# Keys and mixer in one program, tokens by halves, other places for the square root

## The chip, the cores and the metric

The kernel runs on one core of one Trainium2 chip. The metric is the device time of one execution in microseconds (us); less is better. The core's engines are TensorE (PE; its weight loads are PEld), VectorE (DVE), ScalarE (ACT), GpSimd (POOL) and SyncE (SP), which here issues every DMA.

## The reference

One decoder layer on 8 batches of 256 tokens of width 128, and a context of 1601 rows per batch. Three sublayers, each on a layernorm of x and added to x:

```python
def _L0_attn_ref(x, W_in, W_out, dt_bias, A_log, D_skip, norm_weight):   # the mixer
    zxbcdt = x @ W_in                                    # z 256, xs 4x64, Bm 64, Cm 64, dt 4
    dt = jax.nn.softplus(zxbcdt[..., 2 * D_INNER + 2 * N:] + dt_bias)
    decay = jnp.exp(-jnp.exp(A_log) * dt)
    angle = dt[..., None] * inv_freq                     # cos and sin of it rotate 16 pairs of the state
    # scan over 256 steps: h = decay * rot(h) + dt * B (x) xs ; y = h . C
    y = y + D_skip * xs
    y = y * jax.nn.silu(z)
    y = y * lax.rsqrt(jnp.mean(y * y, axis=-1, keepdims=True) + 1e-05) * norm_weight
    return y @ W_out

def _L0_xattn_ref(q, k, v, ...):                         # 16 query heads of 8, one key/value head
    qp, kp, vp = q @ Wq + bq, k @ Wk + bk, v @ Wv + bv
    attn = softmax(qp @ kp.T); return (attn @ vp) @ Wo + bo

def _L0_ffn_ref(x, ...):                                 # 8 experts, the best 2 weighted, and a shared one
```

## The kernel before

The program is written out by hand, engine by engine: each engine gets its list of instructions, and semaphores (`wait_ge`, `then_inc`) tie the lists together. Nothing reorders them, so an engine that waits holds up all that is written behind it. A `nc.Block()` is one such program; at its end every engine waits for all the others. Before the change there are three large blocks.

**Block one, tokens and keys.** SP loads x in two halves, the constants `CST`, `W_in`, then the context, double buffered in `CTX`. VectorE takes moments of all 16 token tiles of 128 tokens (`moments`), ScalarE the root (`deviations`), VectorE normalises (`normalise`). Per batch TensorE transposes the tokens (`turn_xn`) and multiplies by `W_in` (`project`); ScalarE saves z and xs (`keep_projected`), VectorE B, C and dt (`keep_bcd`). Then ten iterations s = 0 to 9 for the keys of 8 batches: 13 transposes of the context (`turn_ctx`), products with the key and value weights (`make_kv`), transposes back (`turn_kv`), read by VectorE (`read_keys`), split into three bfloat16 parts by POOL (`stack_keys`), turned again (`turn_stack`) and saved into `KSall` (`keep_stack`). In between stand the softplus, the sums of decays and the angles of the mixer on VectorE and ScalarE, whose functions need loads of ScalarE's table (`warm` brings them about). At the end ScalarE applies silu to Z (`gate_tokens`).

**Block two, the mixer**, one body per batch of two chunks of 128 tokens. POOL's `mixer(b)` makes the rotated C (its last piece is `c_ready`) and the scaled xs; it may run one body ahead of the others. TensorE's body b: `products(b)`, `turn_y(b-1)`, `state(b)`, `project_y(b-1)`, `turn_b(b+1)`, `turn_c(b+1)` which waits for `c_ready`, `outputs(b)`, `sum_seg(b+1)`. VectorE's: `rotate_b(b+1)`, `mix(b)`, `keep_raw(b-1)`, `make_seg(b+1)`, `gate_y(b)`. ScalarE's: the copies, `make_decays(b+1)`, `square_y(b)`. The RMS norm of the result is done for blocks of four tiles, two batches: VectorE `mean_square(r)`, ScalarE `roots(b)` with the Sqrt table, POOL `scale_block(r)`; then VectorE `variances(r)`, a root, and POOL `normalise_block(r)` for the queries. `SCALES` and `VARIANCES` say after which body these stand. The queries of block 0 are made here, split into parts (`split_queries`, `last_part`), written to DRAM (`part_to_dram`) and read back into `QS[0]`.

**Block three, attention and experts.** 16 passes (batch, half of the heads). Ahead of pass 0, VectorE takes the maxima of its 52 units of scores (L1542; `fill_unit` on TensorE) and of 12 more of pass 1. POOL splits the joined maxima, TensorE turns them, ScalarE saves them, SP's `stack_maxima(0)` brings them into `QR`, and only then may the first `score_rest` of pass 0 run (L1894). In between the queries of blocks 1 to 3 are made.

## Time and profile before

| what | us |
|---|---|
| median of 3 runs | 851.26 (848.53 to 855.12) |
| the profiled execution | 844.45 |
| its span, first to last instruction | 842.6 |
| PE busy | 776.3 |
| DVE busy | 691.4 |
| ACT busy | 567.1 |
| POOL busy | 151.7 |

The profile is of one execution, 1.85 us of which lie around its span. It is 6.8 us shorter than the median of the timed runs, so times are compared as differences. The mean granted TensorE clock was 0.947 of full speed. Over seven tenths of the span, from 238.3 us on, are the passes, the experts and the output.

### The profile page before, as it was taken

How to read it: one execution, taken by the hardware profiler on the slowest of the kernel's cores; microseconds unless marked ns; L12 is line 12 of the kernel's file. 1: busy time of each engine (PE TensorE's matmuls, PEld its weight loads, DVE VectorE, ACT ScalarE, POOL GpSimd, SP SyncE). 2: the span in 40 equal slices, each digit the busy share in tenths (PEclk: the TensorE clock that was granted, in tenths of full speed). 3: DMA queues.
4: the chain of work that ended last, by engine and by line, in shares of the span. 5: the costliest groups of instructions: out<-in, count | busy, mean ns of one | idle time of the engine just before them, and what ended most of it. 6: DMA issues, size and time to landing. Idle time of an engine off the chain costs nothing.

```text
span 842.6 us, 15953 instructions
## 1 busy us (share of the span) xinstructions
PE 776.3 (92%) x5892; PEld 318.1 (38%) x5892; DVE 691.4 (82%) x1374; ACT 567.1 (67%) x1136; POOL 151.7 (18%) x296
## 2 busy tenths in 40 slices
PE   3886598877989999999999999999999999999997
PEld 2554376651223333333333333333333333333545
DVE  5366598748989999999999999999999999654663
ACT  2655445542258888888888888888888888876130
POOL 2044588649210000000000000000000000000000
PEclk9999799975579999999999999999999999999999
DMA  6143000011100000000000000000000000000000
GB/s 183 50 146 87 1 2 2 1 41 34 40 10 16 1 19 2 15 19 1 17 18 1 17 16 4 15 7 13 15 2 18 16 2 2 3 1 1 14 12 26
DMA packets 19916, 18.70 MB, mean 22 GB/s; under 512 B 6904, under 2 KB 16128, under 8 KB 19840
## 3 DMA queue, kind: packets, MB, share of 16 engines
q1 hardware_dynamic: 19840, 17.70, 7.3%
q8 instruction: 47, 0.77, 0.4%
q14 instruction: 29, 0.24, 0.1%
HBM read 14.46 MB, written 2.62 MB: 20 GB/s over the span
## 4 chain that ended last, share of the span: by engine, by line
PE 73%; DVE 2%; SPq 1%; DMA 0%; ACT 0%; issue 0%; POOL 0%; DVEq 0%
PE PS L1903 24%; PE PS L1894 15%; PE PS L1883 14%; PE PS L1855 9%; PE PS L1993 2%; PE PS L1971 2%; PE PS L1973 2%; PE PS L1914 1%; DVE XS L1542 1%; SPq L1340 1%; PE PS L1843 1%; PE PS L1859 1%; PE PS L1983 1%; PE PS L1932 0%; PE PS L1950 0%; DVE st L1527 0%
## 5 line engine op out<-in xcount | busy, mean ns | idle before, releaser
L1542 DVE TENSOR_REDUCE XS<-PS 128x1 f32<-128x512 f32 (+1 forms) x832 | 499.1, 662 | 27.9 <-PE PS L1855 25.9
L1472 ACT ACTIVATE Z<-PS 128x512 f32<-128x512 f32 x832 | 429.6, 602 | 84.2 <-PE PS L1894 81.8
L1855 PE MATMUL PS<-KSall,SCR 64*128 64x512 bf16 x768 | 263.1, 401 | 5.6 <-DVE XS L1542 5.6
L1894 PE MATMUL PS<-SCR,XS 64*128 64x512 bf16 x832 | 230.4, 378 | 2.9 <-DMA SCR<-XS 2.9
L1883 PE MATMUL PS<-SCR,KSall 64*128 64x512 bf16 x832 | 233.1, 381 | 0.0
L1903 PE MATMUL PS<-Z,Vall 128*32 128x512 f32 x1664 | 221.6, 605 | 0.6 <-ACT Z L1472 0.6
L1883 PEld LDWEIGHTS PS<-SCR,KSall 64*128 64x128 bf16 x832 | 58.3, 94 | 169.8 <-ACT Z L1472 142.6
L1855 PEld LDWEIGHTS PS<-KSall,SCR 64*128 64x128 bf16 x768 | 58.2, 94 | 91.7 <-DVE XS L1542 68.1
L1894 PEld LDWEIGHTS PS<-SCR,XS 64*128 64x128 bf16 x832 | 59.9, 95 | 49.0 <-DMA SCR<-XS 3.4
L1783 POOL TENSOR_TENSOR ONall<-XS 128x32 f32<-128x32 f32 x64 | 13.4, 241 | 331.9 <-PE PS L1894 284.4
L1903 PEld LDWEIGHTS PS<-Z,Vall 128*32 128x32 f32 x1664 | 32.7, 108 | 49.1 <-ACT Z L1472 38.8
L1481 ACT ACTIVATE Z<-PS 128x512 f32<-128x512 f32 x20 | 11.9, 596 | 36.7 <-PE PS L1971 36.6
L1768 POOL CAST XS<-XS 128x16 bf16<-128x16 f32 x16 | 3.2, 198 | 182.0 <-DVE XS L1548 182.0
L930 ACT ACTIVATE SCR<-PS 128x512 f32<-128x512 f32 x16 | 9.6, 597 | 24.5 <-PE PS L1149 24.5
L1971 PE MATMUL PS<-SCR,WG 128*128 128x512 f32 x40 | 21.9, 629 | 0.0
L351 ACT ACT_TABLE_LOAD x16 | 20.5, 1283 | 1.8 <-PEq L321 1.6
L1973 PE MATMUL PS<-SCR,WU 128*128 128x512 f32 x40 | 20.4, 592 | 0.0
L721 PE MATMUL PS<-CST,SCR 128*128 128x128 f32 x104 | 15.8, 297 | 3.9 <-DVE SCR L592 3.9
L1207 PE MATMUL PS<-Wout,SCR 128*128 128x128 f32 x64 | 10.2, 310 | 9.8 <-ACT SCR L956 9.6
L709 PE MATMUL PS<-Win,SCR 128*128 128x512 f32 x32 | 17.5, 630 | 0.5 <-ACT SCR L491 0.5
L1148 PE MATMUL PS<-SCR,CST 128*128 128x512 f32 x32 | 17.6, 634 | 0.0
L733 PE MATMUL PS<-SCR,WkvS 128*32 128x512 f32 x64 | 9.6, 668 | 8.2 <-ACT SCR L503 7.5
(252 smaller groups left out, 790.5 us busy)
## 6 DMA issues: line engine op xcount, KB each, us to landing
...
SCR<-XS SPq DMA_DIRECT2D x32, 6.0 KB
```

What stands on the lines that cost most here:

```text
L351: nc.scalar.activation(warmth[:, k:k + 1], eps[:, :], function)
L709: nc.tensor.matmul(bank(ZX[c]), xnT[b % 2][:, c, :], Win[:, 0:2 * DI], start=True, stop=True)
L1148: nc.tensor.matmul(bank(SEG + c), mask_gt, SR[c].rearrange("p h t -> p (h t)"), start=True, stop=False)
L1472: nc.scalar.activation(PB[(p * KT + kt) % PBUFS][:, j, :], bank(fill_bank(n)), ACT.Exp).then_inc(fill_taken, 1)
L1542: nc.vector.tensor_reduce(out, of, axis=AX.X, op=ALU.max, negate=True).then_inc(unit_taken, 1)
L1855: last = nc.tensor.matmul(bank(slot), Q[:, qt * P:(qt + 1) * P], K[:, s * 512:(s + 1) * 512], start=True, stop=True)
L1883: nc.tensor.matmul(bank(fill_bank(n)), KSall[rows, p // 2, kt * P:(kt + 1) * P], QS[p % QBUFS][rows, j // 2 * 512:(j // 2 + 1) * 512], sta ...
L1894: nc.tensor.matmul(bank(fill_bank(n)), KSR[p // 2 % 2][rows, kt * P:(kt + 1) * P], QR[p % QBUFS][rows, j // 2 * 512:(j // 2 + 1) * 512], s ...
L1903: last = nc.tensor.matmul(PS[32 * j:32 * j + 32, ACC, :], Vall[:, p // 2, kt, :], PB[(p * KT + kt) % PBUFS][:, j, :], start=kt == 0, stop= ...
L1971: nc.tensor.matmul(bank(GATE[i % 2]), WG[:, k * P:(k + 1) * P], X3T[:, tokens(q)], start=True, stop=True).then_inc(gate_made, 1)
L1973: nc.tensor.matmul(bank(UP[i % 2]), WU[:, k * P:(k + 1) * P], X3T[:, tokens(q)], start=True, stop=True).then_inc(up_made, 1)
L1993: last = nc.tensor.matmul(bank(DOWN)[:, t * D:(t + 1) * D], Hb[q % 2][:, k, t * P:(t + 1) * P], WD[:, k, :], start=k == 0, stop=k == HT - 1)
```

## The change

- Blocks one and two become one block. The tiles `KVT`, `KF`, `KR`, `KST` move behind the mixer's tiles in the scratch memory, and the mixer's PSUM banks are numbered anew, so that both can be alive at once.
- Tokens by halves: x's first half, the identity and `W_in` are loaded first; moments, root (ScalarE) and normalisation of the first half go ahead of the second half, whose root is made on VectorE by Newton steps (`newton_roots`: 11 short instructions). The casts of constants move behind `keep_bcd(2)`.
- The silu of z is applied as z leaves PSUM (`keep_projected`); `gate_tokens` is gone.
- The keys' iterations go one stage deeper: `make_kv(s-1)`, `turn_kv(s-2)`, `turn_stack(s-3)`. The angles are spread over iterations 3 to 7, the sines stand at s = 8.
- The keys' last `stack_keys(7)`, `turn_stack(7)`, `keep_stack(7)` stand among the mixer's first instructions.
- `SCALES` goes from {2, 4, 6} to {3, 5, 7}, `VARIANCES` from {4, 6} to {4, 7}. POOL's `scale_block(0)` stays after `mixer(4)` and `normalise_block(0)` after `mixer(6)`; `scale_block(1)` goes behind `mixer(7)`, `last_part(0)` behind `scale_block(2)`, `normalise_block(1)` into block three.
- In block three the constant fills of `QR` and `KSR` move from POOL (memset) to ScalarE (`set_rests`), `turn_normed` and `make_queries` of blocks 1 and 2 stand later among the units, and SP's `stack_maxima(0)` goes ahead of the 24 writes of queries of blocks 2 and 3.

```diff
-    step = Steps(eng, steps, k, NORM_STEPS)
-    for n in range(NT):
-        if arrived and n % (NT // 2) == 0:
-            eng.wait_ge(arrived[n // (NT // 2)], 16)
-        last = eng.bn_stats(BS[:, n, :], X[:, n, :])
+    step = Steps(eng, steps, h, NORM_STEPS)
+    tiles = range(h * NT // 2, (h + 1) * NT // 2)
...
+def newton_roots(eng, step, val, inv, err, i32):
+
+    ALU = mybir.AluOpType
+    step(eng.tensor_scalar(inv.bitcast(i32), val.bitcast(i32), 1, None, ALU.logical_shift_right))
+    step(eng.tensor_scalar(inv.bitcast(i32), inv.bitcast(i32), -1.0, RSQRT_SEED, ALU.mult, ALU.add))
+    for k in range(3):
+        step(eng.scalar_tensor_tensor(err, inv, -0.5, val, ALU.mult, ALU.mult))
+        step(eng.tensor_tensor(err, err, inv, ALU.mult))
+        step(eng.scalar_tensor_tensor(inv, err, 1.5, inv, ALU.add, ALU.mult))
...
-            SCALES = {2: 0, 4: 1, 6: 2}
-            VARIANCES = {4: 0, 6: 1}
+            SCALES = {3: 0, 5: 1, 7: 2}
+            VARIANCES = {4: 0, 7: 1}
...
+                plain(0, 0)
+                stack_keys(B - 1)
+                pool.wait_ge(trig_made, 1)
+                pool.wait_ge(mid_act, 4)
                 for b in range(B):
+                    if b:
+                        plain(b, b % 2)
                     mixer(b, b % 2)
                     if b == 4:
                         scale_block(0)
                     if b == 6:
                         normalise_block(0)
-                        scale_block(1)
+                scale_block(1)
                 split_queries(0)
-                normalise_block(1)
+                scale_block(2)
                 last_part(0)
-                scale_block(2)
...
+                    nc.scalar.activation(Z[:, n, :], bank(ZX[c])[:, 0:DI], ACT.Silu)
...
+                moments(dve, norms, 0, X, BS, MV, st, x_in)
+                normalise_quarter(0)
+                normalise_quarter(1)
+                moments(dve, norms, 1, X, BS, MV, st, x_in)
+                later = slice(NT // 2, NT)
+                newton_roots(dve, Steps(dve, S_("later_roots")), st[:, 0, later], st[:, 2, later], st[:, 1, later], i32)
...
+                for s in range(B + 2):
+                    if s == 3:
+                        sum_decays()
+                    if s < B:
+                        for q in range(4):
+                            turn_ctx(s, q)
+                    if 1 <= s <= B:
+                        make_kv(s - 1)
+                    if 2 <= s <= B + 1:
+                        turn_kv(s - 2)
+                    if 3 <= s < B + 2:
+                        turn_stack(s - 3)
...
                 load_queries(1)
-                queries_to_dram(1)
-                sp.wait_ge(q_in_dram[1], per_block)
                 load_queries(2)
-                sp.wait_ge(rests_set, 2)
+                sp.wait_ge(rests_set, 3)
                 load_rests(0)
                 load_rests(1)
                 for p in range(QBUFS):
                     load_rest_queries(p)
+                queries_to_dram(1)
+                sp.wait_ge(q_in_dram[1], per_block)
+                stack_maxima(0)
                 for r in blocks[2:]:
                     queries_to_dram(r)
                 for r in blocks[2:]:
                     sp.wait_ge(q_in_dram[r], per_block)
-                stack_maxima(0)
```

**The keys' end on TensorE.** Before: L721 is `turn_ctx`, L740 `turn_kv`, L733 `make_kv`, L754 `turn_stack`, L1128 and L1139 the mixer's `turn_b(0)` and `turn_c(0)`.

```order
L754 MATMUL PS<-identb,SCR 64x128 x26
L721 MATMUL PS<-CST,SCR 128x128 x13
L740 MATMUL PS<-CST,SCR 128x128 x4
L733 MATMUL PS<-SCR,WkvS 32x512 x4
L754 MATMUL PS<-identb,SCR 64x128 x26
L740 MATMUL PS<-CST,SCR 128x128 x4
L754 MATMUL PS<-identb,SCR 64x128 x52
L373 UNCONDITIONAL_BRANCH
L1114 UNCONDITIONAL_BRANCH
L1128 MATMUL PS<-CST,SCR 128x128 x4
L1139 MATMUL PS<-CST,SCR 128x128 x4
```

After, with L1078, L1098, L1091, L1114 in their places, L1146 and L1157 for the mixer's turns, L1166 and L1167 for `sum_seg(0)`:

```order
L1091 MATMUL PS<-SCR,WkvS 32x512 x4
L1098 MATMUL PS<-CST,SCR 128x128 x4
L1114 MATMUL PS<-identb,SCR 64x128 x26
L1098 MATMUL PS<-CST,SCR 128x128 x4
L1114 MATMUL PS<-identb,SCR 64x128 x26
L1146 MATMUL PS<-CST,SCR 128x128 x4
L1157 MATMUL PS<-CST,SCR 128x128 x4
L1166 MATMUL PS<-SCR,CST 128x512
L1167 MATMUL PS<-bigb,identb 128x512
L1166 MATMUL PS<-SCR,CST 128x512
L1167 MATMUL PS<-bigb,identb 128x512
L1114 MATMUL PS<-identb,SCR 64x128 x26
```

The block's end is gone, and the last `turn_stack` moved behind the mixer's first turns and sums.

**ScalarE in the mixer.** The end of body 2 and the start of body 3 before: L948 and L949 are `square_y`, L981 is the root of `roots`, L956 the copy of `save_yt`.

```order
L948 ACTIVATE SCR<-SCR 128x256
L949 ACTIVATE SCR<-SCR 128x256
L351 ACT_TABLE_LOAD
L351 ACTIVATE warmth<-eps 128x1
L981 ACTIVATE rs<-rs 128x4
L351 ACT_TABLE_LOAD
L351 ACTIVATE warmth<-eps 128x1
L956 COPY SCR<-PS 128x512
```

After, from `square_y(2)` (L732, L733) to the root (L764):

```order
L732 ACTIVATE SCR<-SCR 128x256
L733 ACTIVATE SCR<-SCR 128x256
L740 COPY SCR<-PS 128x512
L723 COPY SCR<-PS 64x2x64
L724 COPY SCR<-PS 64x2x64
L725 COPY SCR<-PS 128x256
L704 COPY SCR<-PS 128x512
L709 COPY SCR<-PS 128x512
L714 ACTIVATE SCR<-PS 128x512 x2
L732 ACTIVATE SCR<-SCR 128x256
L733 ACTIVATE SCR<-SCR 128x256
L362 ACT_TABLE_LOAD
```

The table load and the root that follows it stand behind the whole body 3.

**POOL at the mixer's end.** Before: L882 and L885 are `scale_block`, L891 `normalise_block`, L896 `split_queries(0)`, L900 `last_part(0)`; the first row is the end of `mixer(7)`.

```order
L875 TENSOR_TENSOR SCR<-SCR,EC 128x256
L896 TENSOR_TENSOR ONall<-ONall 128x512
L891 TENSOR_SCALAR SCR<-X,MV,st 128x128 x4
L900 TENSOR_TENSOR ONall<-ONall 128x512
L882 TENSOR_SCALAR SCR<-SCR,rs 128x128 x4
L885 TENSOR_TENSOR X<-X,SCR 128x512
```

After, in the same order of names L582, L589 and L592 (`scale_block`), L603, L607:

```order
L582 TENSOR_TENSOR SCR<-SCR,EC 128x256
L589 TENSOR_SCALAR SCR<-SCR,rs 128x128 x4
L592 TENSOR_TENSOR X<-X,SCR 128x512
L603 TENSOR_TENSOR ONall<-ONall 128x512
L589 TENSOR_SCALAR SCR<-SCR,rs 128x128 x4
L592 TENSOR_TENSOR X<-X,SCR 128x512
L607 TENSOR_TENSOR ONall<-ONall 128x512
```

`last_part(0)` moved behind the second `scale_block`, and its first one ahead of the split.

## Rows read from the trace of the kernel before

**Rows 1.** Windows: width; PE, PEld, DVE, ACT, POOL busy; granted clock; DMA share, GB/s.

```profile
34.40:91.20 56.80, 36.85 (x414) 24.75 (x413) 33.11 (x89) 35.07 (x55) 21.30 (x32) 0.92 0.33 106
91.20:187.00 95.80, 78.41 (x582) 60.17 (x583) 72.79 (x135) 47.22 (x115) 71.17 (x93) 0.89 0.03 8
187.00:238.30 51.30, 42.44 (x98) 10.14 (x99) 44.41 (x88) 9.89 (x18) 27.77 (x31) 0.50 0.15 38
```

**Rows 2.** Timeline up to the keys: start, us, engine, line, work, [idle before].

```profile
5.92 3.38 DVE L128 BATCH_NORM_STATS2 BS<-X 128x6 f32<-128x128 f32 x16 [5.92 <-DMA X<-in_x]
...
11.67 4.17 DVE L152 TENSOR_SCALAR SCR<-X,MV,st 128x128 f32<-128x128 f32 x16
...
17.95 1.02 PE L709 MATMUL PS<-Win,SCR 128*128 128x512 f32 x2
...
34.44 1.47 PE L721 MATMUL PS<-CST,SCR 128*128 128x128 f32 x12
```

**Rows 3.** VectorE steps on tile `st`: ns least, median, most.

```profile
L1592 DVE TENSOR_TENSOR st<-st x12: 161/163/164, 736.0 to 787.2; 128x4 f32<-128x4 f32 x12
```

**Rows 4.** Timeline of the keys' end: two TensorE waits, the mixer's start.

```profile
70.92 0.30 PE L721 MATMUL PS<-CST,SCR 128*128 128x128 f32 x1 [3.16 <-DVE SCR L592]
...
80.15 1.06 PE L733 MATMUL PS<-SCR,WkvS 128*32 128x512 f32 x8 [2.77 <-ACT SCR L503]
...
91.28 0.64 DVE L821 TENSOR_TENSOR SCR<-TRIG,BCD 128x256 f32<-128x256 f32 x1 [3.60 <-PEq L373]
```

**Rows 5.** Timeline of VectorE in the mixer: `mix` of batches 0 and 3 to 7.

```profile
101.51 1.29 DVE L1041 TENSOR_TENSOR SCR<-SCR,PS 128x512 f32<-128x512 f32 x2 [2.23 <-PE PS L1160]
...
128.76 1.28 DVE L1041 TENSOR_TENSOR SCR<-SCR,PS 128x512 f32<-128x512 f32 x2
...
140.47 1.29 DVE L1041 TENSOR_TENSOR SCR<-SCR,PS 128x512 f32<-128x512 f32 x2
...
151.05 1.28 DVE L1041 TENSOR_TENSOR SCR<-SCR,PS 128x512 f32<-128x512 f32 x2
...
162.89 1.28 DVE L1041 TENSOR_TENSOR SCR<-SCR,PS 128x512 f32<-128x512 f32 x2
...
172.02 1.29 DVE L1041 TENSOR_TENSOR SCR<-SCR,PS 128x512 f32<-128x512 f32 x2 [1.12 <-PE PS L1160]
```

**Rows 6.** Timeline round two visits to the square root in the mixer.

```profile
127.54 1.28 ACT L351 ACT_TABLE_LOAD   x1
...
128.95 0.19 ACT L981 ACTIVATE rs<-rs 128x4 f32<-128x4 f32 x1
...
129.44 2.36 POOL L882 TENSOR_SCALAR SCR<-SCR,rs 128x128 f32<-128x128 f32 x4
...
133.09 0.40 POOL L861 COPY SCR<-BCD 128x256 f32<-128x256 f32 x1
...
141.55 0.60 PE L1139 MATMUL PS<-CST,SCR 128*128 128x128 f32 x4
...
150.75 3.28 POOL L891 TENSOR_SCALAR SCR<-X,MV,st 128x128 f32<-128x128 f32 x4 [2.39 <-ACT st L978]
```

**Rows 7.** Timeline of the mixer's end and the attention's first instruction.

```profile
177.69 1.15 POOL L900 TENSOR_TENSOR ONall<-ONall 128x512 bf16<-128x512 f32 x1
...
182.57 2.35 SPq L850 DMA_DIRECT2D SCR<-q_parts  x6
...
187.00 1.09 PE L1837 MATMUL PS<-CST,SCR 128*128 128x128 f32 x4 [0.99 <-PEq L787]
```

**Rows 8.** Timeline of the first maxima and the start of pass 0.

```profile
198.93 2.89 DVE L1527 TENSOR_SCALAR st<-MV 128x4 f32<-128x4 f32 x1
...
234.61 0.63 PE L1883 MATMUL PS<-SCR,KSall 64*128 64x512 bf16 x1
...
235.44 1.58 SPq L1376 DMA_DIRECT2D SCR<-XS  x2
...
238.30 0.61 PE L1894 MATMUL PS<-SCR,XS 64*128 64x512 bf16 x1 [2.88 <-DMA SCR<-XS]
```

More of the change, by code:

```diff
@@ L113 @@
 NORM_STEPS = 3
-GATE_AT = (0, 4, 10, 16)
 QUARTERS = 4
@@ L574, in _ @@
+                body(0, 0, first=True)
+                for b in range(1, B - 1):
+                    body(b, b % 2)
+                    if b == B - 2:
+                        first_part(0)
+                    if b in SCALES:
+                        roots(b)
+                        warm(ACT.Exp)
+                second_part(0)
+                save_yt(B - 2)
+                save_state(B - 1)
+                roots(B - 1)
+                square_y(B - 1)
+                save_yt(B - 1)
             @block.vector
@@ new lines, in turn_ctx @@
+                def turn_ctx(b, q):
+                    if q == 0:
+                        pe.wait_ge(ctx_in[b % 2], 32 * (b // 2 + 1))
+                    after(pe, ctxT_saved[q], b)
+                    if q == 3 and b == 0:
+                        pe.wait_ge(bcd_saved[1], B)
+                    for t in range(CTX_TILES[q]):
+                        last = nc.tensor.transpose(bank(CTXB[q])[:, t * P:(t + 1) * P], CTX[b % 2][:, 4 * q + t, :], ident)
+                    last.then_inc(ctx_turned[q], 1)
```

756 lines of the change are left out of this document (372 added, 384 removed).

## The prediction

> **What bounds the kernel now.** I read the share of each engine first, then the chain that ended last, then windows by stage, then the timeline of each stage that the change touches. From 238.3 us on TensorE is nearly always busy and the change leaves that code alone, so only the first 238.3 us can move. They are three stages [rows 1]. In the keys (56.8 us) no engine is full: TensorE is busy for 36.9 us, ScalarE for 35.1, VectorE for 33.1; the rest is waits such as 3.16 us for VectorE and 2.77 us for ScalarE, and 91.28 us is where the mixer begins, after a last wait of 3.6 us for the end of the block [rows 4]. In the mixer (95.8 us) VectorE and POOL are both busy for over 70 us: each body is a ring through all engines, 9 us without a disturbance, up to 11.8 with one [rows 5]. In the first maxima (51.3 us) VectorE's 64 reductions set the pace; the start of pass 0 then waits for SP [rows 8].
>
> **The change part by part.** Times are of the profiled execution (842.6 us of span and 1.85 around it).
>
> *Tokens by halves.* VectorE begins at 5.92 us. For all tiles statistics take 3.38 us and normalising 4.17 [rows 2]. For half of them the first quarter is ready at about 5.9 + 1.7 (half of 3.38) + 1.2 (aggregates and roots, estimated from the 2.4 us between statistics and normalising) + 1.0 (a quarter of 4.17) = 9.9 us, against 11.67 + 1.0 = 12.7, so TensorE could begin 2.8 us earlier. But behind its half VectorE now does the second quarter (1.0), the second half's statistics (2.6) and 11 Newton steps of 0.16 us [rows 3] plus their hand-over, 0.21 each: 2.3. Only at 15.8 us does it reach `keep_bcd`, for which the second batch's projection waits. That starts at 16.1 instead of 17.95 [rows 2]; the loop behind it keeps its pace, TensorE being full in it, and the keys start at 32.6 instead of 34.44: **1.8 us earlier**. The bound below is 0 (a slower load, a low clock longer), above it 2.8. The silu in `keep_projected` replaces a copy of the same shape on an engine that waits in this loop: nothing.
>
> *Keys.* One stage deeper, nothing that TensorE does in iteration s needs what another engine makes in the same iteration. I walked the ten iterations through with the durations of this trace. The first three remain bound by ScalarE's two table loads and by `sum_decays`, which stands ahead of iteration 3 and waits for the softplus: 11.9 us. Iterations 3 to 7 take 4.2 each, where VectorE's angles and POOL's `stack_keys`, which slow each other, set the pace (21 us). The drain takes 8.5, since `keep_stack(5)` stands behind the sines and a table load. The mixer's first instruction is then 41.4 us after the start of the keys instead of 56.8 [rows 1]. The bounds are 37 (TensorE's busy time, no waits) and 50 (half of the waits stay); I take 41.4, which leaves 4.5 us of waiting.
>
> *The first batch beside the drain.* From the mixer's first instruction to `mix(0)` it was 101.51 - 91.28 = 10.2 us [rows 4, 5]. Now `turn_stack(7)`, ScalarE's save of it, `scale_wout` and `rotate_b(1)` stand between, in one chain: 14.1. So `mix(0)` comes at 32.6 + 41.4 + 14.1 = 88.1 instead of 101.5: **13.4 us earlier**, with 10 to 17 as the ends.
>
> *The mixer.* Here I part from what the edit suggests. POOL runs one body ahead: `mixer(4)` is done when `mix(3)` begins. `scale_block(0)` stands behind it, with 3.65 us of work, and behind that `mixer(5)`, whose `c_ready` TensorE needs early in body 4 [rows 6]. Before, the root came after body 2, at 129.1 us, just when POOL asked for it at 129.44: no wait. With `SCALES` at 3 the root comes a body later, 1.5 us after `mix(4)` begins, while POOL's instruction has not moved. POOL idles for a whole body; with M the start of `mix(4)` it scales from M + 1.5 to M + 5.2 and makes C(5) until M + 10.1 (4.9 us, estimated: before, `mixer(5)`'s first copy at 133.09 and `turn_c(5)` at 141.55 leave it 8.5 at most), where `turn_c(5)` began at M + 1.1 before (141.55 against 140.47). Behind `turn_c` follow outputs, gate, variances and rotation, 9.5 us before (141.55 to 151.05); with VectorE rested I take 8.0, so `mix(5)` is at M + 18.1 instead of M + 10.6. Queued behind POOL's wait are `mixer(5)` and, on TensorE behind `turn_c(5)`, `outputs(4)`, for which VectorE waits too. The same happens at body 6: `normalise_block(0)` stands behind `mixer(6)`. Before, it waited 2.39 us for the root, until 150.75, 0.3 us ahead of `mix(5)` [rows 6]. Now the root comes 1.7 us after `mix(6)`; 3.2 of normalising and 4.9 of C(7) put `turn_c(7)` 9.8 us behind `mix(6)`; without variances or rotation 7.1 more (estimated) lead to `mix(7)`: 16.9 instead of 9.1 [rows 5]. What goes: each table visit on ScalarE cost its neighbouring bodies about 2 us and now lies under the waits. By intervals between calls of `mix`: 0 to 3, 27.3 to 26.3 (`mean_square` leaves body 2); 3 to 4, 11.7 to 9.7; 4 to 5, 10.6 to 18.1; 5 to 6, 11.8 to 9.8; 6 to 7, 9.1 to 16.9. That is 70.5 to 80.8: **10.3 us later**. Ends: 5 earlier (the waits cost nothing) and 16 later (a low clock on top).
>
> A visit is 1.28 us of load and 0.13 until the root runs [rows 6]. The Trainium skill, ScalarE: Activation LUTs, section What ACT_TABLE_LOAD costs, adds a drain of 1.38 us to each load, 2.66 in all; here the instruction behind a load begins at once, so the trace does not agree. By the page both waits would be 1.2 us longer and the forecast 848.7.
>
> *The mixer's end.* `mix(7)` to the next block was 187.0 - 172.0 = 15.0 us. `last_part(0)` was at 177.69, 5.7 behind `mix(7)`. Now it stands behind `scale_block(2)`, which waits for the root in body 7: start at 10.7, end at 11.9. SP's writes and their landing (3.7: from 178.84 to 182.57) and the issues of `QS[0]` (2.35) follow it [rows 7]: SP reaches the block's end 18.1 us behind `mix(7)`. The end waits for SP: **3.1 us later** (2 to 5). `variances(1)`, 1.7 us on VectorE, lies beside the last projection: nothing.
>
> *First maxima.* VectorE's 0.17 us instruction that took 2.89 beside POOL's memsets [rows 8] gives back 2.7; turning the later queries among the units costs 0.4 and the late `QS[0]` 0.3. ScalarE's fills, some 6.7 us, lie ahead of `save_normed(1)`, asked for only about 8 us into the block: nothing, up to 1 if not. `stack_maxima(0)` no longer waits for SP's writes until 235.44; TensorE, though, has its units to fill first and reaches pass 0 at 234.61, and the joining product can run from 235.3 instead of 238.30 [rows 8]: 3.0. The 24 writes go beside pass 0, whose next need of SP is 25 us off. Sum **5.0 us earlier** (3 to 6).
>
> Together: -13.4 + 10.3 + 3.1 - 5.0 = -5.0. Own time 844.45 to 839.4; against the median 851.26 to **846.3 us**.
>
> **The rivals.**
>
> *B, POOL's waits cost nothing.* If C(5) and C(7) come in time after all, the mixer keeps 10.6 and 9.1 for its two bodies and takes 65.5 instead of 80.8: 831.0 us. For it: POOL had slack in other bodies. Against: POOL was busy for 71 of 96 us [rows 1], so its slack is some 3 us a body, and the wait is 9.
>
> *C, the keys gain more, or the stalled bodies catch up.* With POOL silent VectorE's rotations run alone, and the drain is overlapped better: 16 instead of 13.4 and 7 instead of 10.3 give 840.4, somewhat less if both go further.
>
> *D, slower.* TensorE's clock falls in the two waits. In the maxima, where it idles often, it was granted 0.50 of full speed, the lower of its two levels (1.2 of 2.4 GHz), and 0.92 and 0.89 in keys and mixer [rows 1]. At the low level the matmuls behind each `turn_c`, some 6 us, would take about 3 us more in each of bodies 4 to 7: 12 us, 858.3. It decides from 1.3 us a body on. For it: `turn_c(5)` is preceded by 4 us without work. Against: outside the waits TensorE is busy for 8 of 9 us. The Trainium skill, TensorE: Matmul & The Clock Gate, section What's actually happening, says that an idle TensorE falls to 1.2 GHz and a busy one returns to 2.4; rows 1 bear the two levels out, and by the rule D takes at least part of its price.
>
> *E, the keys don't shrink as said.* If POOL and VectorE hold each other up so that the keys keep half of their waits, the first 13.4 are 6: 853.7.
>
> **How the numbers follow.** Forecast 846.3, own range 842 to 851: 0.55. B 0.10, C 0.17, D 0.11, E 0.07. The range 836 to 857 leaves out B and the ends of C and D, under 0.2. A measurement of this kernel tells about 1% (8.5 us) from no change. Faster by over 1% (under 842.7) is B, most of C and an edge of the forecast: 0.28. Slower by over 1% (above 859.8) is a part of D: 0.05. Within it: 0.67.
>
> **What the profile after would show.** Right: the keys begin near 32.6, `mix(0)` near 88; POOL idle for about 9 us ahead of `scale_block(0)` and again ahead of `normalise_block(0)`, released by ScalarE's root; two intervals of 17 to 18 us between calls of `mix`; SP last at the mixer's end; no long VectorE step beside memsets; pass 0's first joining product 46 us behind the block's start. Wrong: no idle time of POOL there (B), a granted clock near 0.5 from body 4 on (D), or `mix(0)` later than 95 (E).

## The result: 0.6% faster, as far apart as forecast, by stages of other sizes

The median of the changed kernel is 844.51 us (841.75 to 848.80, 20 runs), that of the kernel before, run beside it, 848.57 us (844.83 to 855.12, 20 runs). The two medians are 4.1 us apart. The ratio, estimated over all runs, is 0.9942, with a 95% interval of 0.9923 to 0.9961: 4.9 us less (3.3 to 6.5). The forecast was 846.3 against 851.26, a ratio of 0.9942 and 5.0 us less, with "within 1%" as the likeliest case.

The two profiled executions hardly differ: own times 844.45 and 844.17 us, spans 842.6 and 842.4. That of before lies below all 20 timed runs of its kernel, whose median is 4 us higher. Still, they show where the time moved. I cut each at four marks: the first `mix`, the last `mix`, the first load of the third program, the first `score_rest` of pass 0. Before, the third program's first load is this row of SyncE's timeline; the other marks of before are in [rows 5, 8]:

```profile
186.97 2.50 SPq L1360 DMA_DIRECT2D SCR<-q_parts  x6
```

The rows of after that carry the marks, from the timelines of VectorE, GpSimd, SyncE and TensorE (start us, us, engine, line, work):

```profile
78.44 0.49 DVE L445 TENSOR_TENSOR SCR<-TRIG,BCD 128x256 f32<-128x256 f32 x1
...
91.68 1.28 DVE L956 TENSOR_TENSOR SCR<-SCR,PS 128x512 f32<-128x512 f32 x2
```

```profile
117.63 1.28 DVE L956 TENSOR_TENSOR SCR<-SCR,PS 128x512 f32<-128x512 f32 x2
...
125.43 1.29 DVE L956 TENSOR_TENSOR SCR<-SCR,PS 128x512 f32<-128x512 f32 x2 [0.49 <-PE PS L1178]
...
147.34 1.28 DVE L956 TENSOR_TENSOR SCR<-SCR,PS 128x512 f32<-128x512 f32 x2
...
155.57 1.28 DVE L956 TENSOR_TENSOR SCR<-SCR,PS 128x512 f32<-128x512 f32 x2 [0.49 <-PE PS L1178]
...
172.54 0.69 DVE L956 TENSOR_TENSOR SCR<-SCR,PS 128x512 f32<-128x512 f32 x1 [2.64 <-PE PS L1178]
```

```profile
182.50 1.15 POOL L607 TENSOR_TENSOR ONall<-ONall 128x512 bf16<-128x512 f32 x1
...
187.38 2.35 SPq L520 DMA_DIRECT2D SCR<-q_parts  x6
190.13 4.93 SPq L1395 DMA_DIRECT2D SCR<-q_parts  x12
...
191.76 0.17 DVE L1573 TENSOR_SCALAR st<-MV 128x4 f32<-128x4 f32 x1
```

```profile
233.37 1.59 SPq L1411 DMA_DIRECT2D SCR<-XS  x2
...
236.53 0.63 PE L1933 MATMUL PS<-SCR,XS 64*128 64x512 bf16 x1
```

| stretch, us | before | after | difference | forecast |
|---|---|---|---|---|
| start to the first `mix` | 101.5 | 91.7 | -9.8 | -13.4 |
| first to last `mix` | 70.5 | 80.9 | +10.4 | +10.3 |
| last `mix` to the third program | 14.9 | 17.6 | +2.6 | +3.1 |
| from there to the first `score_rest` | 51.3 | 46.4 | -4.9 | -5.0 |
| behind it | 604.3 | 605.9 | +1.6 | 0 |

The differences are taken ahead of rounding.

The last line needs a look, since the change leaves that code alone. The windows of the last 22 us (width; busy time of PE, PEld, DVE, ACT, POOL; granted clock; DMA share, GB/s), first of after, then of a kernel of the experiments below (e5), whose work there is the same:

```profile
820.40:842.40 22.00, 16.52 (x92) 13.11 (x90) 6.20 (x10) 1.19 (x2) 0.00 (x0) 0.84 0.08 25
```

```profile
815.90:837.90 22.00, 16.62 (x102) 11.52 (x100) 7.93 (x13) 1.79 (x3) 0.00 (x0) 1.00 0.09 25
```

The clock granted in this stretch was 0.84 in the profile of after, 0.92 in that of before (820.6 to 842.6), 1.00 in that of e5. It shows most in the last forty matmuls of the program, which take 7.40, 6.22 and 4.70 us. The stretches behind the first `score_rest` last 605.9, 604.3 and 602.9 us. Over all thirteen profiles of this study they last 602.8 to 605.9. So 1.6 us between two profiles say nothing of the change. The stages ahead of it gained 1.8 us in sum, less than the 4.9 us of the timed runs. The time to the first `mix` scatters too: after and seven kernels that differ from it only behind that point reached it between 89.6 and 93.8 us. The mixer repeats to 1.4 us where its code is the same, the end to 1.0, the maxima to 0.1, and the experiments are read by these.

**The mixer.** Two intervals between calls of `mix` carry the loss, 125.43 to 147.34 (21.9 us) and 155.57 to 172.54 (17.0), against 10.6 and 9.1 before [rows 5]. The timeline of GpSimd in after (the bracket is its idle time and what ended it):

```profile
127.45 2.35 POOL L589 TENSOR_SCALAR SCR<-SCR,rs 128x128 f32<-128x128 f32 x4 [11.25 <-ACT rs L764]
...
131.09 0.40 POOL L565 COPY SCR<-BCD 128x256 f32<-128x256 f32 x1
...
136.06 0.61 POOL L577 TENSOR_TENSOR SCR<-SCR,EC 128x256 f32<-128x256 f32 x1 [0.18 <-POOL SCR L448]
...
157.59 3.12 POOL L598 TENSOR_SCALAR SCR<-X,MV,st 128x128 f32<-128x128 f32 x4 [12.04 <-ACT st L762]
```

and of TensorE in the first of the two intervals:

```profile
129.48 1.13 PE L1225 MATMUL PS<-Wout,SCR 128*128 128x128 f32 x8 [2.88 <-ACT SCR L740]
131.63 1.09 PE L1146 MATMUL PS<-CST,SCR 128*128 128x128 f32 x4 [1.02 <-POOL SCR L565]
136.82 1.09 PE L1157 MATMUL PS<-CST,SCR 128*128 128x128 f32 x4 [4.10 <-POOL SCR L577]
```

GpSimd idles for 11.25 us ahead of `scale_block(0)` and for 12.04 ahead of `normalise_block(0)`, both until ScalarE's root. Before, it had the root when it came at 129.44 and waited 2.39 us for the second [rows 6]. C(5) is ready at 136.7 us and TensorE idles for 4.10 us for it. What the forecast put into a rival is there as well: after the idle time TensorE's four transposes take 1.09 us at L1157 (0.60 before, at L1139, [rows 6]). The windows of after:

```profile
131.00:136.00 5.00, 1.09 (x4) 0.72 (x4) 3.03 (x5) 0.58 (x1) 4.17 (x7) 0.50 0.00 2
136.00:142.00 6.00, 5.18 (x25) 5.21 (x26) 0.00 (x0) 0.58 (x1) 5.04 (x9) 0.50 0.00 0
142.00:147.00 5.00, 5.00 (x27) 2.56 (x26) 4.59 (x15) 2.10 (x6) 2.91 (x4) 0.77 0.00 2
160.00:165.00 5.00, 4.23 (x25) 3.79 (x26) 0.00 (x0) 1.48 (x4) 4.10 (x8) 0.53 0.00 0
```

The granted clock is 0.50 from 131 to 142 us, the lower level (1.2 GHz). It falls again in the second wait, to 0.53 from 160 to 165 us, but there it has risen when C(7) is ready: `turn_c(7)` begins at 165.42 us, with C(7) made at 165.27, and the clock from 165 us on is 1.00.

**The keys.** From 32.8 us, when the keys start, to the mixer's first instruction at 78.44 it takes 45.6 us (56.8 before, [rows 1]; forecast 41.4). The timeline of TensorE:

```profile
40.01 1.64 PE L1078 MATMUL PS<-CST,SCR 128*128 128x128 f32 x13 [2.58 <-DMA SCR<-in_ctx]
...
45.72 1.12 PE L1124 MATMUL PS<-DT,CST 128*128 128x64 f32 x4 [2.49 <-DVE DT L889]
46.63 2.98 PE L1078 MATMUL PS<-CST,SCR 128*128 128x128 f32 x13
...
53.16 1.64 PE L1078 MATMUL PS<-CST,SCR 128*128 128x128 f32 x13
...
69.44 1.06 PE L1091 MATMUL PS<-SCR,WkvS 128*32 128x512 f32 x8
...
76.43 1.60 PE L1114 MATMUL PS<-identb,SCR 128*64 128x128 bf16 x26 [1.99 <-ACT KSall L665]
...
87.32 0.92 PE L1114 MATMUL PS<-identb,SCR 128*64 128x128 bf16 x26
89.61 1.16 PE L1178 MATMUL PS<-SCR 64*128 64x128 f32 x16 [1.37 <-ACT KSall L665]
```

**The end of the mixer and the first maxima.** SyncE is last at the end of the block, as forecast: `last_part(0)` at 182.50 us (177.69 before), the loads of `QS[0]` at 187.38 (182.57 before, [rows 7]). In the third program VectorE's step at L1573 takes 0.17 us, where its like took 2.89 [rows 8], and pass 0's first joining product begins at 236.53 instead of 238.30 [rows 8], 46.4 us behind the start of its program instead of 51.3.

### The profile page after: what moved, and what is told of

Read it like the earlier page. It is cut to its first block, busy times and chain, and to the rows that moved or that the text cites. A ratio compares the mean times of both kernels' runs of the same rounds, so it can differ in the third digit from the quotient of the medians.

```text
span 842.4 us, 15954 instructions
## 1 busy us (share of the span) xinstructions
PE 779.9 (93%) x5892; PEld 321.0 (38%) x5892; DVE 683.2 (81%) x1386; ACT 569.2 (68%) x1140; POOL 141.6 (17%) x289
## 4 chain that ended last, share of the span: by engine, by line
PE 74%; DVE 2%; POOL 1%; issue 0%; ACT 0%; DVEq 0%; POOLq 0%
PE PS L1942 24%; PE PS L1933 15%; PE PS L1922 14%; PE PS L1894 9%; PE PS L2032 3%; PE PS L2010 2%; PE PS L2012 2%; PE PS L1953 1%; DVE XS L1588 1%; PE PS L1882 1%; PE PS L1898 1%; PE PS L2022 1%; PE PS L1971 0%; PE PS L1989 0%; PE PS L1876 0%; POOL SCR L1844 0%
## 5 line engine op out<-in xcount | busy, mean ns | idle before, releaser
L1527 ACT ACTIVATE Z<-PS 128x512 f32<-128x512 f32 x20 | 11.9, 596 | 36.7 <-PE PS L2010 36.6
L2010 PE MATMUL PS<-SCR,WG 128*128 128x512 f32 x40 | 21.9, 629 | 0.0
L1068 PE MATMUL PS<-Win,SCR 128*128 128x512 f32 x32 | 17.7, 636 | 1.2 <-DVE BCD L838 0.7
L1166 PE MATMUL PS<-SCR,CST 128*128 128x512 f32 x32 | 18.7, 670 | 0.0
L1078 PE MATMUL PS<-CST,SCR 128*128 128x128 f32 x104 | 14.4, 294 | 3.0 <-DMA SCR<-in_ctx 2.6
L978 DVE COPY rs<-SCR 128x2 f32<-128x2 f32 x8 | 2.0, 252 | 18.5 <-PE PS L1225 18.4
L1710 DVE TENSOR_TENSOR X<-X,PS 128x512 f32<-128x512 f32 x4 | 2.8, 688 | 17.4 <-PE PS L2032 17.4
```

The source lines that it names most:

```text
L1068: nc.tensor.matmul(bank(ZX[c]), xnT[b % 2][:, c, :], Win[:, 0:2 * DI], start=True, stop=True)
L1166: nc.tensor.matmul(bank(SEG + c), mask_gt, SR[c].rearrange("p h t -> p (h t)"), start=True, stop=False)
L2010: nc.tensor.matmul(bank(GATE[i % 2]), WG[:, k * P:(k + 1) * P], X3T[:, tokens(q)], start=True, stop=True).then_inc(gate_made, 1)
```

## Experiments

Eleven kernels ran. "Mixer" is the time from the first to the last `mix`, "end" from there to the third program, "maxima" from there to the first `score_rest`; all from the profiles. The ratio is to the kernel before, run beside each.

| kernel | first `mix` | mixer | end | maxima | ratio (95%) |
|---|---|---|---|---|---|
| before | 101.5 | 70.5 | 14.9 | 51.3 | 1 |
| after | 91.7 | 80.9 | 17.6 | 46.4 | 0.9942 (0.9923 to 0.9961) |
| e1, roots back | 91.7 | 74.2 | 17.6 | 46.4 | 0.9822 (0.9780 to 0.9864) |
| e2, before with late roots | 102.9 | 89.4 | 15.1 | 49.6 | 1.0208 (1.0163 to 1.0254) |
| e3, last part first | 92.3 | 81.3 | 13.1 | 46.4 | 0.9851 (0.9812 to 0.9889) |
| e4, keys drained first | 93.3 | 81.3 | 18.6 | 46.4 | 0.9896 (0.9854 to 0.9938) |
| e5, TensorE kept busy | 91.2 | 79.7 | 17.7 | 46.4 | 0.9902 (0.9870 to 0.9934) |
| e6, rests on GpSimd | 93.8 | 80.8 | 17.6 | 46.4 | 0.9954 (0.9928 to 0.9981) |
| e7, stack late | 91.9 | 82.2 | 17.6 | 49.7 | 0.9978 (0.9957 to 0.9998) |
| e8, roots in bodies 3, 5 | 91.1 | 77.9 | 18.3 | 46.4 | 0.9887 (0.9858 to 0.9916) |
| e9, drain reordered | 86.9 | 80.8 | 17.6 | 46.4 | 0.9868 (0.9839 to 0.9898) |
| e10, roots in bodies 2, 4 | 89.6 | 65.2 | 17.6 | 46.4 | 0.9742 (0.9712 to 0.9771) |
| e11, e10, e9 and e3 together | 87.5 | 63.9 | 13.1 | 46.4 | 0.9626 (0.9597 to 0.9655) |

e1 to e4 share their runs of the kernel before, and so do e5 to e8 and e9 to e11.

### e1: the roots of the changed kernel put back

```diff
-            SCALES = {3: 0, 5: 1, 7: 2}
+            SCALES = {2: 0, 4: 1, 7: 2}
```

> The changed kernel with its three square roots after bodies 2, 4 and 7 instead of 3, 5 and 7; nothing else differs. Theory P (GpSimd waits a whole body for a root, twice, and holds back the next batch's c_ready): both idle stretches of GpSimd (11.25 us ahead of scale_block(0), 12.04 us ahead of normalise_block(0)) shrink to under 3 us, the time from the first to the last mix falls from 80.9 us to 69 to 72 us, and the whole from 844.5 to 833 to 836 us, a ratio to the kernel before of about 0.983. Rival B (those waits are cover only; what they hold back would be late anyway): mix to mix stays within 2 us of 80.9 and the time within 1 us of 844.5. Rival G (gained in the mixer, given back at its end, because the last root and scale_block(2) then come last): mix to mix 70, but the next block starts no more than 5 us earlier, time 840.

Measured: mixer 74.2 us, time 836.84 us, ratio 0.9822. GpSimd's two idle times are 2.4 us each. Theory P holds in the two waits, and rival B falls. The 6.7 us of the mixer were all kept at the third program (183.47 against 190.13 us), so rival G falls too. But 74.2 is above the 69 to 72 expected, and the time just above the 833 to 836. The intervals are 8.6, 8.6, 9.1, 15.3, 11.7, 11.9, 9.1: the fourth has 3.6 us more than in before. Both kernels have the same event there: ScalarE's two table loads hold back its copy for `project_y(2)`. The row of e1 from TensorE's timeline:

```profile
120.92 2.05 PE L1225 MATMUL PS<-Wout,SCR 128*128 128x128 f32 x8 [3.22 <-ACT SCR L740]
```

In before the same eight products came behind an idle time of nearly the same length:

```profile
131.27 1.13 PE L1207 MATMUL PS<-Wout,SCR 128*128 128x128 f32 x8 [2.88 <-ACT SCR L956]
```

They took 1.13 us there and 2.05 here, and the matmuls behind them are slow until about 131 us. The window of e1 from there on, with a granted clock of 0.53 (0.97 ahead of it, 1.00 behind):

```profile
120.90:131.00 10.10, 10.03 (x39) 8.73 (x41) 5.63 (x8) 1.95 (x6) 7.79 (x11) 0.53 0.00 0
```

So nearly the same idle time of TensorE left the interval at 11.7 us in one kernel and went with 15.3 in the other. That the low clock makes the difference is read from these rows; no run here fed TensorE at this place.

### e2: the same fault put into the kernel before

```diff
-            SCALES = {2: 0, 4: 1, 6: 2}
-            VARIANCES = {4: 0, 6: 1}
+            SCALES = {3: 0, 5: 1, 6: 2}
+            VARIANCES = {5: 0, 6: 1}
```

> The kernel before, with the roots of its first two groups after bodies 3 and 5 instead of 2 and 4 (the third stays after body 6), and the first variances in body 5 instead of 4. Theory P: the two waits of GpSimd appear in a kernel that has nothing else of the change, mix to mix grows from 70.5 us to 79 to 85 us, and the time from 848.6 to 857 to 863 us (ratio 1.010 to 1.017). Rival B: within 1 us of 848.6. Rival O (the waits cost only together with the new order of the mixer's first batch): under 3 us.

Measured: mixer 89.4 us, 869.15 us, ratio 1.0208: 18.9 us in the mixer, more than any theory said, and rivals B and O fall. GpSimd, from its timeline:

```profile
139.35 2.36 POOL L882 TENSOR_SCALAR SCR<-SCR,rs 128x128 f32<-128x128 f32 x4 [8.94 <-ACT rs L981]
...
168.84 3.14 POOL L891 TENSOR_SCALAR SCR<-X,MV,st 128x128 f32<-128x128 f32 x4 [11.91 <-ACT st L978]
171.95 2.36 POOL L882 TENSOR_SCALAR SCR<-SCR,rs 128x128 f32<-128x128 f32 x4
```

The second wait is dearer here than in after: 24.3 us between the last two calls of `mix` against 17.0. This kernel's `scale_block(1)`, 3.65 us of work, stands behind `normalise_block(0)` and ahead of `mixer(7)`, and `turn_c(7)` comes 13.4 us behind `mix(6)` where it came 9.9 behind it in after. The other 3.8 us lie behind `turn_c(7)` (10.9 us to `mix(7)` instead of 7.1), where TensorE now works at the low clock. Its row and window in e2:

```profile
181.38 1.09 PE L1139 MATMUL PS<-CST,SCR 128*128 128x128 f32 x4 [4.61 <-POOL SCR L870]
```

```profile
182.00:187.00 5.00, 5.00 (x24) 4.86 (x23) 0.27 (x1) 0.59 (x1) 0.84 (x2) 0.50 0.00 0
```

So the price of a wait depends on what is queued behind it, and the changed kernel had moved that piece out of the way. That the clock makes the rest of the difference is read from the rows and not tested.

### e3: last_part(0) ahead of scale_block(2)

```diff
-                scale_block(2)
                 last_part(0)
+                scale_block(2)
```

> The changed kernel with last_part(0) ahead of scale_block(2) on GpSimd, the two lines exchanged, nothing else. Theory Q (the last of the three copies of the first queries, made 10.0 us behind the last mix, sets when SyncE's loads land and so the end of the block): last_part(0) runs at about 176 instead of 182.5 us, the next block starts 2.5 to 3.5 us earlier, time 841 to 842 us. Rival: GpSimd's scale_block(2) and VectorE's last copy (184.94 us) set the end anyway, gain under 1 us. Rival: the block ends earlier, but the first score of the passes waits for something that did not move, gain in the block and none at the passes.

Measured: `last_part(0)` at 176.40 us, the end 13.1 us instead of 17.6, 839.53 us. Theory Q holds and both rivals fall; the gain is 4.5 us where 2.5 to 3.5 were expected, and it is all there at the first `score_rest` (the maxima take 46.4 us as ever). The ratio says 7.7 us against after, with an interval of some 4 to 11; the rows account for 4.5.

### e4: the overlap alone taken out

```diff
@@ TensorE
+                turn_stack(B - 1)
+                pe.wait_ge(v_saved, B)
+                ...
                 turn_b(0, 0)
                 turn_c(0, 0)
                 for c in range(CH):
                     sum_seg(0, c)
-                turn_stack(B - 1)
-                ...
@@ VectorE
+                keep_stack(B - 1)
+                scale_wout()
                 rotate_b(0, 0)
@@ ScalarE
-                ahead(0, 0)
                 keep_stack(B - 1)
+                ahead(0, 0)
```

> The changed kernel with the last batch of keys finished ahead of the mixer's first batch: turn_stack(7), its two copies and the scaling of the output weights come before rotate_b(0), turn_b(0) and the first copy of ahead(0,0); one program still, no barrier. It takes the overlap alone out of the change. Theory V (the overlap hides most of the drain): the first mix comes 4 to 7 us later than 91.7 us, since the drain of the last batch (from 78 to about 82 us) then stands ahead of the 13.2 us of the mixer's first batch, and the time rises by as much, to 849 to 851. Rival W (the first mix waits for the stack of the last batch and its copies in the changed kernel too, at 87 to 89 us, so the overlap is worth little): the first mix moves by less than 2 us and the time by less than 2 us; it may even come earlier.

Measured: first `mix` at 93.3 us, 1.7 later than in after, within the 89.6 to 93.8 of kernels whose code is the same up to there; 844.25 us, ratio 0.9896, so no time was lost either. The scatter lies mostly ahead of the drain. From TensorE's `make_kv(7)` to the first `mix` it is 23.2 us in e4, and 22.2 to 23.9 in after and the seven kernels like it. Rival W holds: the mixer's first batch beside the drain is worth under 2 us, and perhaps nothing.

e4 is one program still, so the block's end itself, with its wait of 3.6 us [rows 4], was not put back. The 9.8 us of this part are 1.6 from the tokens and 11.2 from the keys up to the mixer's first instruction (56.8 to 45.6), less 3.0 that the first batch takes longer (13.2 instead of 10.2), as it now holds the end of the keys' work. How the 11.2 us divide among the deeper loop, the block's end and the work moved elsewhere is not shown: no run takes them apart.

### e5: TensorE kept busy through the first wait

```diff
+                def fill(n):
+                    for _ in range(n):
+                        nc.tensor.transpose(bank(C_TURN)[:, 0:P], ident, ident)
...
+                    if b == 4:
+                        fill(9)
                     if not first:
                         project_y(b - 1)
+                    if b == 4:
+                        fill(3)
```

and `fill(14)` in `turn_c(5)` ahead of its wait for `c_ready`.

> The changed kernel with 26 transposes of the identity added on TensorE in body 4, into the bank of C_TURN that nothing reads then: 9 ahead of project_y(3), 3 ahead of turn_b(5), 14 ahead of the wait for c_ready in turn_c(5), a little less than the 2.88, 1.02 and 4.10 us for which TensorE is idle there in the changed kernel. Their results are overwritten and used by nothing. GpSimd's wait for the root stays as it is. Theory K (the wait costs twice: GpSimd comes late, and TensorE, idle meanwhile, then runs at a granted clock of 0.50 from 131 to about 144 us): with TensorE kept busy the clock stays at 1.00, mix(4) to mix(5) takes 18 to 19 us instead of 21.9, and the time falls by 3 to 4 us against the changed kernel. Rival L (the lateness is GpSimd's alone, the low clock falls in idle time): within 1 us of 21.9. Rival M (the clock falls in spite of the transposes): 22 us or more, since they then take twice their time.

Measured: the windows of e5 beside those of after above:

```profile
131.00:136.00 5.00, 4.37 (x26) 3.76 (x24) 3.26 (x5) 0.64 (x2) 4.46 (x6) 0.66 0.00 2
136.00:142.00 6.00, 4.29 (x28) 3.50 (x30) 1.36 (x2) 0.92 (x2) 5.00 (x9) 1.00 0.00 0
142.00:147.00 5.00, 4.26 (x41) 2.87 (x38) 4.76 (x16) 3.24 (x10) 3.55 (x5) 1.00 0.01 2
```

The clock still fell for part of the first window (0.66), but it is 1.00 from 136 us on, and TensorE goes from `turn_c(5)` to the products of batch 5 in 5.0 us (137.66 to 142.63) where after needs 8.5 (136.82 to 145.35). Yet the interval shrinks only from 21.9 to 20.6 us. The other five kernels with this code (e3, e4, e6, e7, e9) take 21.8 to 21.9, so the 1.3 us are real, but few. Theory K has the mechanism and not the price: 3.5 us of TensorE's time bring 1.3. Rival L, within 1 us of 21.9, is nearly as close, and rival M falls. The rows of VectorE in e5 say why:

```profile
140.61 0.69 DVE L968 TENSOR_TENSOR SCR<-SCR,PS 128x512 f32<-128x512 f32 x1 [5.66 <-PE PS L1213]
...
142.36 0.86 DVE L993 BATCH_NORM_STATS2 BS<-X 128x6 f32<-128x128 f32 x4
...
144.03 0.74 DVE L445 TENSOR_TENSOR SCR<-TRIG,BCD 128x256 f32<-128x256 f32 x1
144.80 1.15 DVE L446 TENSOR_TENSOR SCR<-TRIG,BCD 128x256 f32<-128x256 f32 x1
...
146.97 1.28 DVE L956 TENSOR_TENSOR SCR<-SCR,PS 128x512 f32<-128x512 f32 x2
```

Behind the gate come the variances, the rotation of B(6) and then `mix(5)`, without a gap: VectorE is late next. The gate came 2.5 us sooner behind `mix(4)` than in after (14.3 us instead of 16.8), and 1.2 of these went again in VectorE's work behind it: in after the rotation took 0.42 and 0.43 us in its first two steps, in e5 0.74 and 1.15, with GpSimd at work beside it.

### e6 and e7: the two parts of the first maxima

```diff
@@ e6: GpSimd (and SyncE's order up to load_rest_queries as before)
+                for k in range(QBUFS):
+                    nc.gpsimd.memset(QR[k], 0.0)
+                nc.gpsimd.memset(KSR[0], 1.0)
+                ...
@@ e6: ScalarE
-                set_rests()
@@ e7: SyncE
-                stack_maxima(0)
                 for r in blocks[2:]:
                     queries_to_dram(r)
                 for r in blocks[2:]:
                     sp.wait_ge(q_in_dram[r], per_block)
+                stack_maxima(0)
```

> The changed kernel with the zeroes and ones of the rests set by GpSimd's memsets again, where the kernel before has them, and SyncE's order up to them as before (first copy of block 1's queries, then the loads); stack_maxima(0) stays early. Theory (memsets hold VectorE's short steps by 2.7 us and nothing else of this part counts): from the start of the third program to the first score_rest 48 to 50 us instead of 46.4, time 2 to 3.5 us above the changed kernel. Rival (the first score_rest waits for the joined maxima alone, which come at the pace of VectorE's reductions; the short steps have slack): under 1 us.

> The changed kernel with stack_maxima(0) back behind the 24 writes of the queries of blocks 2 and 3 and their waits; nothing else. Theory (SyncE sends the maxima as soon as they are saved, at 233.4 us; behind the writes they would go 2 to 3.5 us later): first score_rest 49 to 50 us behind the start of the third program instead of 46.4, time 2.5 to 3.5 us above the changed kernel. Rival (the writes are done before the maxima are saved, since block 1's queries now go out earlier): under 1 us.

Measured: e7 behaves as its theory says, 49.7 us instead of 46.4, 847.63 us. SyncE issues the maxima at 238.43 us, and TensorE waits 2.91 us for them, as it waited 2.88 before [rows 8]:

```profile
241.34 0.61 PE L1933 MATMUL PS<-SCR,XS 64*128 64x512 bf16 x1 [2.91 <-DMA SCR<-XS]
```

e6 refutes the forecast's other term: with the memsets back on GpSimd the maxima take 46.4 us, to the tenth what they take in after. GpSimd in e6 sets them from 210.49 us on, 18.3 us into the program, since its `scale_block` and two `normalise_block` stand ahead of them in the changed order; before they began 12.1 us in (199.06), on top of VectorE's short step. In e6 no short step of VectorE is near:

```profile
204.62 0.17 DVE L1572 TENSOR_SCALAR st<-MV 128x4 f32<-128x4 f32 x1
```

```profile
210.49 2.73 POOL L1857 MEMSET SCR<- 128x1024 bf16 x3
```

So the long step came from two moments that met, and moving GpSimd's other work ended it; giving the memsets to ScalarE was not needed. e2, which keeps the order of before, shows what such a step costs: the memsets begin there while the short step runs, it takes 1.11 us instead of 2.89, and the maxima take 49.6 us instead of 51.3, shorter by as much as the step.

### e8 and e10: the roots where ScalarE is idle

```diff
@@ both
-            SCALES = {3: 0, 5: 1, 7: 2}
+            SCALES = {2: 0, 4: 1, 7: 2}
@@ both, ScalarE, at the end of a body
-                    if b in SCALES:
-                        roots(b)
-                        warm(ACT.Exp)
@@ e8, ScalarE's body, behind ahead(b + 1, 1 - h)
+                    if b - 1 in SCALES and b < B - 1:
+                        roots(b - 1)
+                        warm(ACT.Exp)
@@ e10, at the same place
+                    if b in SCALES:
+                        roots(b)
+                        warm(ACT.Exp)
@@ e10
-            VARIANCES = {4: 0, 7: 1}
+            VARIANCES = {3: 0, 7: 1}
```

> The changed kernel with VectorE's mean squares after bodies 2, 4 and 7, and ScalarE's roots of groups 0 and 1, with their two table loads each, inside bodies 3 and 5, between the copies ahead(b + 1) and the exponentials of the decays, where ScalarE is idle for 2.7 to 5.6 us in both kernels. Theory N (the roots cost the mixer in two ways: placed late they stall GpSimd, placed at a body's end their 3.0 us of table loads hold back save_yt and so TensorE, after which its clock fell in the run with the early roots: 15.3 us from mix(3) to mix(4) there against 11.7 in the kernel before): in the gap they hold neither; mix to mix 66 to 71 us against 80.9 in the changed kernel and 74.2 with the early roots, and the time 830 to 834 where the kernel before has 851.6. Rival (the gap is not free: the exponentials come behind the loads, and each root costs 2 to 3 us in the body it stands in): mix to mix 73 to 76 us, the same time as with the early roots.

> As the last run with the roots inside a body, but one body earlier: mean squares in bodies 2, 4 and 7, the roots of groups 0 and 1 between ahead(3) and the exponentials of body 2, and between ahead(5) and those of body 4; the first variances in body 3 instead of 4. There GpSimd was found still idle for 5.83 and 7.31 us ahead of scale_block(0) and normalise_block(0), since it reaches scale_block(0) at 117.6 us, at the end of body 2, and the root came at 123.2. Theory N, with the place corrected: GpSimd's idle time ahead of both goes below 1.5 us, ScalarE's loads hold no other engine up by more than 1 us, mix to mix is 65 to 69 us against 80.9 in the changed kernel, and the time 12 to 16 us below it. Rival (the GpSimd work itself, 3.7 and 3.2 us ahead of the next C, costs what is left and TensorE's clock falls behind it): 72 to 75 us, no better than the roots at the ends of bodies 2 and 4.

e8 measured: mixer 77.9 us, worse than e1, 840.52 us. The expectation missed, and so did its rival's 73 to 76. The reason was a place, not the mechanism: ScalarE's loads hold up neither TensorE nor VectorE there by more than 0.2 us in body 3, but GpSimd reaches `scale_block(0)` at the end of body 2, so a root inside body 3 still left it idle for 5.83 and 7.31 us. e10, one body earlier: mixer 65.2 us, 828.33 us, ratio 0.9742. The rows of e10 (ScalarE, then GpSimd):

```profile
110.89 1.28 ACT L362 ACT_TABLE_LOAD   x1
...
112.88 0.21 ACT L767 ACTIVATE rs<-rs 128x4 f32<-128x4 f32 x1 [0.50 <-DVE rs L987]
113.11 1.28 ACT L362 ACT_TABLE_LOAD   x1
...
114.51 1.06 ACT L714 ACTIVATE SCR<-PS 128x512 f32<-128x512 f32 x2
```

```profile
115.86 2.65 POOL L589 TENSOR_SCALAR SCR<-SCR,rs 128x128 f32<-128x128 f32 x4
...
135.56 3.42 POOL L598 TENSOR_SCALAR SCR<-X,MV,st 128x128 f32<-128x128 f32 x4
```

Neither GpSimd instruction has an idle time ahead of it, and the mixer is 5.3 us shorter than in the kernel before. The rival (no better than e1) falls.

### e9 and e11: the drain in another order, and all together

```diff
@@ TensorE
                 turn_b(0, 0)
+                turn_stack(B - 1)
                 turn_c(0, 0)
                 for c in range(CH):
                     sum_seg(0, c)
-                turn_stack(B - 1)
@@ ScalarE: keep_stack(5) ahead of warm(ACT.Exp), and
-                ahead(0, 0)
+                save_btt(0, 0)
                 keep_stack(B - 1)
+                save_ctt(0, 0)
@@ VectorE: keep_stack(6) behind rotate_b(0, 0) and rotate_c()
```

> The changed kernel with four instructions moved at the end of the keys: on ScalarE keep_stack(5) ahead of the table load for the exponentials, and keep_stack(7) between save_btt(0) and save_ctt(0); on VectorE keep_stack(6) behind the rotations of batch 0; on TensorE turn_stack(7) ahead of turn_c(0). Theory D (the keys came 4.4 us later than forecast partly because the drain is a chain of such saves: rotate_b(0) stands behind keep_stack(6), whose transpose waited 1.99 us for ScalarE's keep_stack(5) behind a table load, and mix(0) behind turn_stack(7), which came at 87.3 us though its keys were stacked at 78.7): the mixer's first instruction moves from 78.4 to 75 to 76.5 us, the first mix from 91.7 to 85 to 88, the time by 4 to 6 us. Rival (the chain through GpSimd's C(0), c_ready and the sums of the decays sets the first mix, not the stack): 1 to 2 us only.

> The changed kernel with all three: the roots inside bodies 2 and 4, the reordered drain of the keys, and last_part(0) ahead of scale_block(2). If the three act in different stages, their gains add: 12 to 16 for the roots, 4 to 6 for the drain, about 3 for the end of the mixer, 19 to 25 us below the changed kernel, a ratio to the kernel before of 0.965 to 0.972. Rival (they overlap, since a batch that comes earlier meets another wait, or the clock falls in a stage that was full before): 12 to 17 us.

e9 measured: the mixer's first instruction at 75.27 us instead of 78.44, the first `mix` at 86.86 instead of 91.68, 839.47 us. From `make_kv(7)` to the first `mix` it is 17.2 us, where after and the seven kernels like it take 22.2 to 23.9: 5 us, clear of the scatter. Theory D holds. e11: 818.70 us, ratio 0.9626 (0.9597 to 0.9655), 3.7% below the kernel before and 3.2% below the changed one. Its first `score_rest` comes at 210.9 us instead of 236.5; of these 25.6 us 4.2 are ahead of the first `mix`, 17.0 in the mixer, 4.5 at its end. The gains add, even a little above 19 to 25, and the rival (12 to 17) falls.

## Why the forecast came out, step by step

**Tokens: right.** The second batch's projection starts at 16.27 us (forecast 16.1, before 17.95 [rows 2]), after the eleven Newton steps, 0.17 us each and 2.2 together; the keys start at 32.8 (32.6).

**Keys: the mechanism was right, the size was not.** Forecast 41.4 us, measured 45.6. By the terms of the walk-through: the first three iterations 13.8 instead of 11.9 (from 32.8 to the transposes at 46.63), because the context of batch 2 lands only at 40.0 us, a transfer that I had not put into the sum (2.58 us of waiting), and VectorE's step for `sum_decays` comes 2.49 us late; the five iterations behind them 22.8 instead of 21 (to 69.44), the first at a low clock (0.58): its transposes take 2.98 us, the later ones 1.64, and it takes 6.5 us where e5, e7, e8 and e10 needed 4.0 for it; the drain 9.0 instead of 8.5.

**The first batch beside the drain: 13.2 us instead of 14.1,** but the overlap as such is worth under 2 us (e4). The first `mix` then stands at the end of a chain that the change itself orders badly: the keys of batch 7 are stacked at 78.7 us and turned only at 87.32 (e9).

**The mixer: the sum was right to a tenth by luck, as three of its terms were not.** 80.9 us against 80.8. The mechanism was right: GpSimd waited for both roots, if for 11.25 and 12.04 us where about 9 were forecast. The term that was mis-sized is the interval of body 4: 21.9 instead of 18.1. GpSimd began to scale 2.0 us behind `mix(4)` instead of 1.5 and took 5.7 us for C(5) up to `turn_c(5)` instead of 4.9, so that `turn_c(5)` came 11.4 us behind `mix(4)` instead of 10.1; and from there to `mix(5)` it took 10.5 us instead of 8.0. Of these 2.5 us the low clock is 1.2 (in e5, with the clock up, it took 9.3); the rest is that I gave VectorE a rest there and it has gate, variances and rotation in a row. Two other intervals paid it back: 3 to 4 took 7.8 instead of 9.7, and 5 to 6 took 8.2 instead of 9.8. The forecast gave a table visit that goes about 2 us in each; against before these intervals are 3.9 and 3.6 us shorter. The second wait came out step by step: `turn_c(7)` 9.9 us behind `mix(6)` (9.8), and 7.1 more to `mix(7)` (7.1). TensorE's clock fell in the first wait, to 0.50 from 131 us on, so rival D had the mechanism, and the sign that the forecast named for it was there. Its price of 3 us in each of four bodies was not: in body 4 it was right for TensorE (3.5 by e5) and wrong for the kernel (1.3), in bodies 5 and 7 the clock was 1.00, and in the second wait it was back in time. The Trainium skill, TensorE: Matmul & The Clock Gate, section What's actually happening, says that an idle TensorE falls to 1.2 GHz. By that rule the clock should have fallen in both waits; the trace agrees (0.50 and 0.53).

**ScalarE's table loads.** A load takes 1.28 us and the next instruction begins within 0.02 us of its end (110.89 + 1.28 = 112.17, and the next at 112.18 in e10). The drain of 1.38 us that the Trainium skill, ScalarE: Activation LUTs, section What ACT_TABLE_LOAD costs, adds is not seen in these rows, and the 1.2 us that it would have added to each wait were not paid.

**The end of the mixer: right,** 17.6 for 18.1, and for the reason given: e3 took away 4.5 us by exchanging two lines.

**First maxima: the sum right (46.4 for 46.3), one cause wrong.** `stack_maxima(0)` is worth 3.3 us (e7; forecast 3.0). The 2.7 us of the held step did go, but they would have gone with the memsets on GpSimd too (e6).

**The total.** Of -5.0 the stages of this pair of profiles show -1.8, mainly since the way to the first `mix` gained 3.6 less. The timed runs show 4.9 (their medians 4.1). Both levels are lower than the forecast had them, as the 20 runs of before have a median 2.7 us below that of its first three. That the difference agrees with the forecast is in part luck: in which stage the median execution of before is slower than its profiled one stays open, as each kernel has one profile. Of the rivals, B is refuted by e1 and e2; E did not come, since the keys lost 11.2 of their 56.8 us; C asked for a first `mix` 16 us earlier and got 9.8.
